# Second stage of a spectral gating kernel on one core: the first column transform moved between the row gate and the statistics, the argument quarters reordered, the square roots placed inside the next tile's turn

### What does this kernel compute?

```python
gx = x.reshape(b * 32, 32, h, w)                       # after _gn(x)
x_h = gx.mean(axis=3, keepdims=True); x_w = gx.mean(axis=2, keepdims=True)
hw = einsum("oc,bcln->boln", w1, concat([x_h, x_w.T])) + b1
gated = gx * sigmoid(xh_g) * sigmoid(xw_g.T)
x1 = (gated - mu) / sqrt(var + EPS) * gn_gamma + gn_beta
x2 = pointwise(depthwise3x3(gx, w_dw) + b_dw, w_pw) + b_pw
fmap = bilinear_resize(abs(rfft2(gx)).mean(axis=-1))
wts = einsum("bc,bchw->bhw", softmax(mean(x1)), x2) + einsum("bc,bchw->bhw", softmax(mean(x2)), x1)
weights = wts[:, None] + fmap[:, None] * w_fp.sum(axis=1) + b_fp
x = x + gx * sigmoid(weights)
```

### What does the change do?

TensorE: column transform 0 goes between the row gate and the statistics, ahead of arguments 2 and 3; the Nyquist column follows them. Row transform 0 waits for the last transposed copy ("a5") and no longer for the two small edge copies behind it ("pad0", "pad1"), which row transform 1 now waits for. Turn fill 3 goes ahead of the frequency turn. ScalarE: the squares of column transform 0 go between the sigmoids, the other three follow the gate's square pass, and the two square-root passes go into the turn of the next tile, behind its first and second copy. VectorE: the additions of squares 0 and 1 and the normalisation in two halves (quarters 0 and 3, then 1 and 2) are spread between the multiplications. The argument quarters come in the order 0, 3, 1, 2; the offset that the multiplications read is copied beside the mean.

```diff
--- before.py
+++ after.py
@@ -101,7 +101,7 @@
     return {"c_" + n: np.ascontiguousarray(a, dtype=np.float32) for n, a in c.items()}
 
 
-ARG_ROWS = [0, 1, 3, 2]
+ARG_ROWS = [0, 3, 1, 2]
 PAIRS = HEADS // 2
 TURN = P + 9 * NG
 FILL_PAIRS = [2, 0, 2, 0, 1, 2]
@@ -262,7 +262,7 @@
         RC = carve(64)
         RS = carve(64)
         CS = carve(64)
-        MEAN = carve(1)
+        MEAN = carve(2)
         FRL = carve(GC)
         EDGE = carve(6)
         POWER = carve(1)
@@ -339,12 +339,12 @@
         vector_constant = steps("vector_constant", ["kcon"])
         tensor_turn = steps("tensor_turn", [f"a{k}" for k in range(len(TURN_FILLS))])
         scalar_turn = steps("scalar_turn", [f"{n}{k}" for k in range(len(TURN_FILLS)) for n in "ta"] + ["pad0", "pad1"])
-        tensor_spectrum = steps("tensor_spectrum", [f"b{k}" for k in range(4)] + ["nyq"]
-                                + [f"d{k}" for k in range(4)] + ["t"])
-        scalar_spectrum = steps("scalar_spectrum", [f"b{k}" for k in range(4)] + ["nyq"]
-                                + [f"d{k}" for k in range(4)] + ["gsum", "fm", "fmap"])
+        tensor_spectrum = steps("tensor_spectrum", [f"b{k}" for k in range(4)]
+                                + ["d0", "nyq", "d1", "d2", "d3"] + ["t"])
+        scalar_spectrum = steps("scalar_spectrum", [f"b{k}" for k in range(4)]
+                                + ["d0", "nyq", "d1", "d2", "d3"] + ["gsum", "fm", "fmap"])
         scalar_root = steps("scalar_root", ["root0", "root1"])
-        vector_spectrum = steps("vector_spectrum", ["nyq"] + [f"d{k}" for k in range(4)] + ["sum0", "sum1"])
+        vector_spectrum = steps("vector_spectrum", ["d0", "d1", "nyq", "d2", "d3", "sum0", "sum1"])
         tensor_back = steps("tensor_back", ["wmap", "gsum", "fmap"] + [f"arg{q}" for q in range(4)])
         vector_back = steps("vector_back", ["wmap", "mean"] + [f"mul{q}" for q in range(4)])
         vector_out = steps("vector_out", [f"mean{q}" for q in range(4)])
@@ -732,7 +732,11 @@
                                    ACT.Copy).then_inc(scalar_turn.done(f"a{k}"), 1)
                     if k == 3 and before is not None:
                         frequencies(before)
+                    if k == 0 and before is not None:
+                        root(before, 0)
                     if k == 1:
+                        if before is not None:
+                            root(before, 1)
                         gate_columns(i, u)
                         if before is not None:
                             group_sums(before)
@@ -749,7 +753,7 @@
                                ACT.Copy).then_inc(scalar_spectrum.done(f"b{k}"), 1)
 
             def root(i, s):
-                act.wait_ge(vector_spectrum.sem, vector_spectrum.at(i, f"d{2 * s + 1}"))
+                act.wait_ge(vector_spectrum.sem, vector_spectrum.at(i, "d3" if s else "nyq"))
                 part_ = MAG[:, :, 16 * s:16 * s + 16, :].rearrange("p j n k -> p j (n k)")
                 act.activation(part_, part_, ACT.Sqrt).then_inc(scalar_root.done(f"root{s}"), 1)
 
@@ -813,19 +817,19 @@
                 if back:
                     sigmoid(i - 1, 0)
                     sigmoid(i - 1, 1)
-                nyquist(i)
+                squares(i, 0)
                 if back:
                     sigmoid(i - 1, 2)
                     sigmoid(i - 1, 3)
+                nyquist(i)
                 gate_stats(i, new)
-                for k in range(3):
+                for k in range(1, 4):
                     squares(i, k)
-                root(i, 0)
-                squares(i, 3)
-                root(i, 1)
                 if new:
                     turned(i + 1, 1 - u, i)
                 else:
+                    root(i, 0)
+                    root(i, 1)
                     group_sums(i)
                     frequencies(i)
                     frequency_map(i)
@@ -1196,7 +1200,7 @@
 
                 dve.wait_ge(pool_front.sem, pool_front.at(i, "rstd"))
                 if begun(i - 2):
-                    dve.wait_ge(vector_back.sem, vector_back.at(i - 2, "mul3"))
+                    dve.wait_ge(vector_back.sem, vector_back.at(i - 2, "mean"))
                 dve.scalar_tensor_tensor(par[:, 7:8], par[:, 2:3], -1.0, par[:, 6:7], op0=ALU.mult,
                                          op1=ALU.mult).then_inc(vector_front.done("shift"), 1)
                 dve.tensor_tensor(par[:, 5:6], par[:, 4:5], par[:, 6:7], op=ALU.mult).then_inc(vector_front.done("std"), 1)
@@ -1204,7 +1208,13 @@
 
                 dve.tensor_scalar(par[:, 8:9], par[:, 6:7], 1.0 / 64, None, ALU.mult).then_inc(vector_front.done("r64"), 1)
                 dve.tensor_scalar(par[:, 9:10], par[:, 5:6], 2.0, 1.0, ALU.mult, ALU.add).then_inc(vector_front.done("offset"), 1)
-                for q in (0, 3, 1, 2):
+
+            def normalise_quarters(i, u, quarters):
+                par = PAR[u]
+                dve.wait_ge(vector_front.sem, vector_front.at(i, "shift"))
+                for q in quarters:
+                    if begun(i - 2):
+                        dve.wait_ge(vector_back.sem, vector_back.at(i - 2, f"mul{ARG_ROWS.index(q)}"))
                     dve.tensor_scalar(natural_rows(X[u], q), XS[:, q * 1024:q * 1024 + 1024].rearrange("p (h w) -> p h w", w=64),
                                       par[:, 6:7], par[:, 7:8], ALU.mult, ALU.add).then_inc(vector_front.done(f"gx{q}"), 1)
 
@@ -1348,18 +1358,19 @@
                 if q == 0:
                     if begun(i - 1):
                         dve.wait_ge(vector_out.sem, vector_out.at(i - 1, "mean3"))
-                    dve.tensor_copy(MEAN, PAR[u][:, 2:3]).then_inc(vector_back.done("mean"), 1)
+                    dve.tensor_copy(MEAN, PAR[u][:, 2:10:7]).then_inc(vector_back.done("mean"), 1)
+                dve.wait_ge(vector_back.sem, vector_back.at(i, "mean"))
                 dve.wait_ge(scalar_back.sem, scalar_back.at(i, f"sig{q}"))
 
                 r = ARG_ROWS[q]
                 dve.scalar_tensor_tensor(SIG[r].rearrange("p (h w) -> p h w", w=64),
-                                         SIG[r].rearrange("p (h w) -> p h w", w=64), PAR[u][:, 9:10], natural_rows(X[u], r),
+                                         SIG[r].rearrange("p (h w) -> p h w", w=64), MEAN[:, 1:2], natural_rows(X[u], r),
                                          op0=ALU.add, op1=ALU.mult).then_inc(vector_back.done(f"mul{q}"), 1)
 
             def add_mean(i, u, q):
                 dve.wait_ge(vector_back.sem, vector_back.at(i, f"mul{q}"))
                 r = ARG_ROWS[q]
-                dve.tensor_scalar(SIG[r], SIG[r], 0.5, MEAN, ALU.mult,
+                dve.tensor_scalar(SIG[r], SIG[r], 0.5, MEAN[:, 0:1], ALU.mult,
                                   ALU.add).then_inc(vector_out.done(f"mean{q}"), 1)
 
             def period(i, u, new=True):
@@ -1377,15 +1388,19 @@
                     multiply(i - 1, 1 - u, 1)
                 if new:
                     variance(i + 1, 1 - u)
+                squares(i, 0)
+                if new:
+                    normalise(i + 1, 1 - u)
+                    normalise_quarters(i + 1, 1 - u, (0, 3))
                 gate_small(i)
                 if back:
                     multiply(i - 1, 1 - u, 2)
+                squares(i, 1)
+                if back:
                     multiply(i - 1, 1 - u, 3)
+                if new:
+                    normalise_quarters(i + 1, 1 - u, (1, 2))
                 nyquist(i)
-                squares(i, 0)
-                squares(i, 1)
-                if new:
-                    normalise(i + 1, 1 - u)
                 squares(i, 2)
                 squares(i, 3)
                 weights(i)
@@ -1410,6 +1425,8 @@
                 add_low(0, 0, q)
             variance(0, 0)
             normalise(0, 0)
+            normalise_quarters(0, 0, (0, 3))
+            normalise_quarters(0, 0, (1, 2))
             column_sums(0, 0)
             filter_mean(0, 0)
             logits(0)
@@ -1742,9 +1759,9 @@
                 mm(bank[6][:, 384:385], grows[:, :], SM[:, 18:19], start=True, stop=True).then_inc(tensor_gate.done("const"), 1)
 
             def row_transform(i, k):
-                if k == 0:
-                    pe.wait_ge(scalar_turn.sem, scalar_turn.at(i, "pad1"))
-                elif k >= 2:
+                if k < 2:
+                    pe.wait_ge(scalar_turn.sem, scalar_turn.at(i, "pad1" if k else "a5"))
+                else:
                     pe.wait_ge(scalar_spectrum.sem, scalar_spectrum.at(i, f"b{k - 2}"))
                 for c in range(8):
                     n = 8 * k + c
@@ -1757,7 +1774,7 @@
             E_COS, O_COS, O_SIN, E_SIN = range(4)
 
             def nyquist(i):
-                pe.wait_ge(scalar_spectrum.sem, scalar_spectrum.at(i, "b3"))
+                pe.wait_ge(scalar_spectrum.sem, scalar_spectrum.at(i, "d0"))
                 for part, w, t in ((0, NSIN, O_SIN), (1, COS, E_SIN)):
                     for j in range(2):
```

(21 more changed lines are left out.)

### What did one profiled run look like?

How to read it: one execution, slowest core, us unless ns; L and a number is a source line. 1 busy time by engine, 2 the same in 40 slices (tenths; PEclk the granted TensorE clock), 3 DMA queues, 4 the chain that set the end, 5 groups by cost and what they waited for, 6 DMA issues and landing times.

```text
span 7059.2 us, 141169 instructions
## 1 busy us (share of the span) xinstructions
PE 6183.2 (88%) x46582; PEld 4970.0 (70%) x46582; DVE 5627.0 (80%) x10496; ACT 5057.2 (72%) x7191; POOL 1090.9 (15%) x554
## 2 busy tenths in 40 slices
PE   1777778669999999999999999999999999999998
PEld 1556555257777777777777777777777777777776
DVE  4998995558888888888888888888888888888887
ACT  4666562247777777777777777777777777777776
POOL 7888881210000000000000000000000000000000
PEclk8878888989999999999999999999999999999998
DMA  8767660433333333333333333333333333333332
GB/s 294 263 247 259 254 254 15 138 109 120 118 113 112 112 112 112 112 117 119 112 112 112 117 119 115 112 112 112 112 112 114 120 114 112 112 112 119 117 114 93
DMA packets 529058, 945.37 MB, mean 134 GB/s; under 512 B 380944, under 2 KB 414832, under 8 KB 496240
## 3 DMA queue, kind: packets, MB, share of 16 engines
q1 hardware_dynamic: 495616, 936.28, 37.7%
q10 hardware_dynamic: 33280, 8.39, 0.5%
q0 software_dynamic: 112, 0.05, 0.0%
HBM read 622.70 MB, written 321.91 MB: 134 GB/s over the span
## 4 chain that ended last, share of the span: by engine, by line
issue 56%; PE 18%; DVE 13%; POOL 6%; ACT 4%; DVEq 0%; DMA 0%; SPq 0%; POOLq 0%; ACTq 0%
PE pair L1711 5%; POOL arena L517 4%; DVE arena L1174 3%; PE pair L1752 2%; PE pair L1788 2%; PE pair L1778 1%; DVE arena L1272 1%; PE pair L1824 1%; DVE arena L1208 1%; DVE arena L1355 1%; PE pair L1457 1%; PE pair L1810 1%; ACT arena L771 1%; DVE arena L896 1%; DVE arena L1329 1%
## 5 line engine op out<-in xcount | busy, mean ns | idle before, releaser
L1711 PE MATMUL pair<-turn,arena 128*128 128x164 f32 x8192 | 1262.5, 307 | 4.6 <-DVE arena L1208 3.5
L1711 PEld LDWEIGHTS pair<-turn,arena 128*128 128x128 f32 x8192 | 1154.5, 190 | 122.1 <-issue 108.8
L1778 PEld LDWEIGHTS pair<-arena,dft_col 64*128 64x128 f32 x8192 | 929.3, 227 | 340.1 <-issue 186.3
L1778 PE MATMUL pair<-arena,dft_col 64*128 64x256 f32 (+1 forms) x8192 | 1130.0, 440 | 2.6 <-ACT arena L771 1.3
L1752 PE MATMUL pair<-dft_row,arena 128*128 128x128 f32 x8192 | 1031.2, 279 | 114.7 <-ACT arena L743 114.7
L1752 PEld LDWEIGHTS pair<-dft_row,arena 128*128 128x128 f32 x8192 | 954.3, 192 | 133.2 <-ACT arena L743 125.6
L1174 DVE SCALAR_TENSOR_TENSOR arena<-arena,pair 128x1024 f32<-128x1024 f32 x512 | 623.0, 1217 | 421.3 <-PE pair L1684 410.0
L553 POOL TENSOR_TENSOR arena<-arena 128x1 f32<-128x1 f32 x128 | 70.4, 550 | 4331.6 <-DVE arena L1191 4331.6
L748 ACT ACTIVATE arena<-pair 128x1024 f32<-128x1024 f32 x512 | 516.8, 1009 | 276.0 <-PE pair L1752 276.0
L693 ACT ACTIVATE arena<-arena 128x1024 bf16<-128x1024 f32 x512 | 582.1, 1137 | 179.2 <-DVE arena L1174 179.2
L1272 DVE TENSOR_TENSOR arena<-arena 128x1024 f32<-128x1024 f32 x512 | 677.1, 1323 | 17.0 <-DVE arena L1266 0.2
(11 more groups left out here) (234 smaller groups left out, 10173.2 us busy)
## 6 DMA issues: line engine op xcount, KB each, us to landing
arena<-in_x SPq DMA_DIRECT2D x256, 2048.0 KB, 7.7
out<-arena SPq DMA_DIRECT2D x512, 512.0 KB, 4.1
arena<-low SPq DMA_DIRECT2D x768, 68.0 KB, 2.5
low<-arena SPq DMA_DIRECT2D x96, 256.0 KB, 2.0
map_turn<-arena SPq DMA_DIRECT2D x256, 64.0 KB, 1.5
arena<-map_turn SPq DMA_DIRECT2D x1024, 16.0 KB
col_sums<-arena ACTq DMA_DIRECT2D x32, 256.0 KB, 3.9
arena<-col_sums SPq DMA_DIRECT2D x128, 64.0 KB, 3.8
```

The lines of the kernel that those rows point to most:

```text
L1711: ins = mm(at_, X[u][:, (c0 + c) * P:(c0 + c + 1) * P], turn[:, :], start=True, stop=True)
L1778: ins = mm(dst[:, :, low_:32], dft_col[s, w], AH[s, 8 * k:8 * k + 8, t, 0:32 - low_], start=(low_ == 0), stop=(low_ == 1))
```

### What were the times without the change?

| | before |
|---|---|
| time, median of 3 runs | 7060.3 us (7058.12 to 7063.82) |
| the profiled execution's own time; its span | 7061.0 us; 7059.2 us |
| TensorE busy (PE) | 6183.2 us, 88% |
| VectorE busy (DVE) | 5627.0 us, 80% |
| ScalarE busy (ACT) | 5057.2 us, 72% |
| GpSimd busy (POOL) | 1090.9 us, 15% |
| one period, from first row transform to first row transform | 4010.04 to 4053.13 us |
| in the stretch of 43.06 us from 4010.04: PE, DVE, ACT busy; granted clock | 40.59, 35.33, 33.78 us; 0.92 |

### Did it help?

The kernel now needs 3.9% more time.

| | before | after |
|---|---|---|
| time, median | 7061.4 us (7058.12 to 7063.82) | 7337.9 us (7337.23 to 7340.56) |
| ratio | 1 | 1.0393, 95% interval 1.0375 to 1.0411 |
| span of the profiled execution | 7059.2 us | 7335.4 us |

What follows compares the result with a forecast made beforehand. The prediction saw no engine full and a loop through TensorE, VectorE and ScalarE setting the period. It summed 7060 - 56 (edge copies) + 6 (GpSimd's power) + 4 (square roots) = 7014 us, range 6975 to 7058.

Steps and rivals of the forecast that it cites:

- The loop that it described: Row transform 0, row gate, VectorE's work to the column sums, column gate, turn fills, ScalarE's last copies; said to set the period.
- the edge copies: Row transform 0 no longer waits for the two edge copies: about 0.44 us in each of 127 periods, 56 us gained.
- the square roots: Two 1.08 us passes behind the turn's first copies; delay just absorbed by ScalarE's idling, 0.03 us a period left, 4 us.
- TensorE's earlier arrival: Column transform fills 0.48 us before the statistics; only lengthens TensorE's later 0.55 us wait for VectorE's column sums; counted nothing.
- VectorE's wait for GpSimd: VectorE's normalisation may stand some 0.05 us per period for GpSimd's power, 6 us added.
- The way to a slower time that the prediction had named: ScalarE's copies about 1 us late, TensorE's frequency map and last fill waiting: about 7130 us; chance of slower 0.08.

### Why was the prediction wrong?

The forecast was 7014 us, faster than 7060 us; the measured time is 7338 us. The loop that it described (row transform, row gate, VectorE's chain, column gate, turn fills, last copies) is the one that sets the period. Two of its terms were right (the edge copies, the square roots), one was set to nothing and cost most (TensorE's earlier arrival), one was ten times too small (VectorE's wait for GpSimd).

**Main cause: TensorE's clock fell in the group sum, 2.02 us a period, 257 us in all.** With column transform 0 moved forward TensorE did its arguments and column transforms at the full clock (median 7.32 us for the column transforms of a period, where it had been 8.70 us), came early to the product that makes the constant, and idled 2.79 us there for VectorE. Behind this wait the granted clock went from 1.00 to 0.50, and the group sum (the matmuls behind the column gate, which the rest of the turn stands behind) took 3.42 us instead of 1.92 us. With nothing added but ten products without use in that wait the clock stayed at 1.00 in the group sum, which was back at 1.92 us in every period, and the time fell from 7338 to 7081 us. The step that failed: the prediction saw that TensorE would come earlier to a wait for VectorE, and said that what it saves "only lengthens that wait. I count nothing for it." That is true of the order of events and false of the price: the idle time is not on the loop, but the clock behind it is. The kernel before had a slow stretch as well, with the granted clock at 0.50 in the arguments and column transforms; but there TensorE had slack (two products put into the gap ahead of that stretch kept the clock up in 56 of 92 periods, and the time fell by 8 us only). The trace before showed that 0.50, and the prediction did not look at the granted clock by stretch.

**The normalisation's wait for GpSimd: put at 0.05 us a period, measured 0.55 us, 70 us in all.** The addition of squares 0 was moved beside GpSimd's power. The power lasted 0.97 us there instead of 0.55 us, and VectorE waited 0.44 us for it. With the order at this place put back as before (small gate operations and multiplication 2 first), the power took 0.55 us, and the stretch from row gate to column gate fell from 20.86 to 20.31 us; the 0.11 us beyond the wait are not traced to one operation. Against the kernel before, the stretch grew by 0.63 us (20.23 to 20.86 us). The prediction gives no row for its 0.05 us and did not ask what the power would run beside. The Trainium skill states in "SBUF — State Buffer", Who interferes with whom, that a VectorE instruction with two SBUF inputs contends with a GpSimd instruction that reads SBUF. The addition has two SBUF inputs and the power reads SBUF, and the 0.97 against 0.55 us agree. The rows also show a limit: in the kernel before, a multiplication with two SBUF inputs ran beside the power too, and the power kept its 0.55 us; there VectorE's instruction started 0.18 us behind the power, while the addition started 0.13 us ahead of it. No run changed that order alone.

**The edge copies: 0.44 us a period, 56 us, right.** With this part alone in the kernel before, the time fell from 7060 to 6997 us, by 63 us, and the stretch from column gate to row transform from 10.43 to 9.99 us. In the changed kernel the gain is there and buried: row transform 0 waits 0.46 instead of 0.89 us.

**The square roots inside the turn: put at 0.03 us, right.** With the clock kept up by the ten products, the changed kernel with its roots inside the turn takes 9.99 us from column gate to row transform, exactly what the kernel before with only the edge copies moved takes, where the roots stand ahead of the turn. The way to a slower time that the prediction had named, ScalarE's copies falling behind the roots, did not happen; the slower time came by a way that it had not named.

The sum closes: 7060 - 56 (edge copies) + 70 (beside GpSimd) + 257 (clock) = 7331 us, measured 7338 us. With both losses repaired, by the ten products and the old order around GpSimd's power, the changed kernel took 7012 us. That is close to the forecast of 7014 us, and shows that the sum missed nothing else of size. It is no gain over the edge copies alone (6997 us): the rest of the change brought nothing.

**What stays open.** That the clock fell behind the wait in front of the constant, and that work put into the wait keeps it up, is shown; which waits or which work tip it in general is not. Closing the gap in front of the statistics is not enough: the kernel before with two products in that gap took 7051 us and its clock did not fall in the group sum, where TensorE's slack was spread over waits of 0.99, 0.48 and 0.59 us. Nor does reopening the gap in the changed kernel help: 7331 us, with the group sum over 3 us in 72 of 88 periods. In that run the length of the wait in front of the constant did not decide alone: the group sum was slow in 48 of 52 periods with a wait of 2.79 us, in all 27 with one of 1.33 to 1.38 us, and in none of the 9 without a wait. Short waits do not keep the clock up everywhere either: in the kernel before, the clock fell in every period, 12.6 to 16.4 us after row transform 0, where TensorE's only waits are 0.47 us in front of the row sums and 0.48 us in front of the statistics.

### What carries over to other kernels?

Read the granted clock of TensorE stretch by stretch before moving its work, and note which slow stretch stands in front of a wait (here it cost little) and which in work that the loop waits for (here 257 us). Work moved to an earlier place can lengthen a wait somewhere else; ask which instruction stands behind that wait, since it may run at half the clock. Price a small GpSimd operation whose result VectorE needs from a row with the neighbour that it will have, and look at which of the two starts first.

### What did the runs show of the hardware that was not expected?

Ten products without use, 2.39 us of TensorE work in each period, made a kernel 256 us faster (7338 to 7081 us). One GpSimd power of 128 x 1 elements took 0.55 us where a VectorE multiplication of 128 x 1024 elements started 0.18 us behind it, and 0.97 us where a VectorE addition of 128 x 512 elements had started 0.13 us ahead of it. The group sum took 1.92 us at a granted clock of 1.00 and 3.64 us in the periods in which it stood at 0.50 throughout.
